# Second attention of a gated cross-attention block: joined value and ones blocks, later statistics, a finish split between VectorE and GpSimd

## The chip, the cores and the metric

The kernel runs on one core of a Trainium2 chip. The metric is the device time of one execution in microseconds. Three runs of the kernel before took 332.66, 333.69 and 334.71 us; the median is 333.69 us. The core's engines work from queues of their own and meet at semaphores: PE (TensorE) does matmuls and transposes into PSUM, DVE (VectorE) and ACT (ScalarE) read PSUM and SBUF, POOL (GpSimd) reads SBUF alone and issues the gathers, SP issues the other DMAs.

## The reference

16 sequences of 128 tokens with 128 features go through two layers. Each layer adds a gated cross-attention and then a gated mixing network. All is float32.

```python
x = x + tanh(g_xattn[0]) * xattn0(layernorm(x), ctx)       # 16 heads of 8, 77 keys, with biases
x = x + tanh(g_ffn[0])   * experts(layernorm(x))           # 8 experts, the best 2 per token
x = x + tanh(g_xattn[1]) * xattn1(layernorm(x), ctx, mask) # 16 heads of 8, 77 keys
x = x + tanh(g_ffn[1])   * channel_mixing(layernorm(x))

def xattn1(x, y, pad_mask, Wq, Wkv):
    q = (x @ Wq.T) split in heads;  k, v = (y @ Wkv.T) split in heads
    attn = softmax(where(pad_mask, q * d**-0.5 @ k.T, -1e9))
    return attn @ v, heads joined

def channel_mixing(x, W_r, W_k, W_v, mu_r, mu_k):
    xr, xk = mixes of x and x one token earlier
    return sigmoid(xr @ W_r.T) * (relu(xk @ W_k.T) ** 2 @ W_v.T)
```

The change lies in `xattn1` and in what surrounds it: the sum of the experts' rows ahead of it, the layer norm of its input and of its output, and the first half of the channel mixing behind it.

## The kernel before

One sequence is one tile: 128 tokens on the partitions. The order of the work is written out by hand, engine by engine, as a loop over slots t = 0 to 18 (`slots`, B + 3 of them for B = 16 tiles). In slot t different engines work on different tiles; `stage(t, k)` is true where tile t - k exists.

In slot t of the second attention (layer 1):

- PE computes the scores of tile t (L322, four groups of four heads), transposes the output of tile t - 2 (L332), transposes the shifted scores of tile t - 1 in ten chunks (L293), computes the query of tile t + 1 (L283, L287), and weighs tile t - 1 (L305). Of the 77 keys, 64 ("main") of two heads make a chunk of 128 rows, and the last 13 ("rest") of eight heads make another: eight main chunks and two rest chunks, in the groups REST, EVEN and ODD. `weigh` multiplies each with a block-diagonal block of values in `vbd` (32 columns) into one half of the PSUM bank, and again with a block of ones in `ones_bd` into the other half, which gives the denominators: 4 + 4 matmuls for each of three groups, 24 in all. In some slots fillers run first: `FILLS` and `keep_busy` multiply constants (L122) so that PE isn't idle.
- DVE takes the maxima of tile t - 1 in two halves (L447), then the reciprocal of the denominators of tile t - 3 (L479), subtracts the maxima in three parts (L487), and at the end of the slot waits for POOL's residual of tile t - 3 and takes its statistics (L453). Behind this come in some slots the combine of one tile of the experts' rows (L1598 twice, statistics L1603, aggregates L103), and aggregates for the mixing's norm.
- ACT reads the weighed output of tile t - 2 (L416), reads it again once transposed (L411, which waits for an earlier residual), applies the exponential in three pieces (L394), copies the query (L399, L403) and normalises tile t + 2 (L385). In even slots that waits for `experts_rstd`, which counts the finished pairs of tiles.
- POOL multiplies the heads of tile t - 3 with the reciprocals (L262), adds them to the residual (L265), builds the values of tile t (L231 main, L236 rest; behind the weighing of tile t - 2) and the keys of tile t + 1 (L223). Behind this, in `FINISH_SLOTS` 4, 7, 10 and 12, comes `finish`, the layer norm's factor and shift for a pair of tiles in five small operations (L106, the power L108, L1567, L113, L115), each waiting for the one ahead of it; in `GATHER_SLOTS` 0, 1, 3, 4, 6 to 9 two gathers by indirect DMA (L1556) of one tile's expert rows; and from slot 10 on the mixing's rstd (L106, L108) and eight normalised tiles (L1700).

PE can begin the scores of tile t + 1 when POOL has built its keys in slot t, ACT has its query, and DVE has subtracted the first two parts of tile t.

The tail is the channel mixing over five groups of tiles (4, 4, 4, 2, 2): transposes (L1730), keys (L1737), gates (L1744) and values (L1755) on PE; difference, mixes, square and gate on DVE (L1829, L1835, L1842, L1852, L1860); copies, relu and gate on ACT. `run` issues PE's part. Group 3 can be transposed when DVE has normalised tiles 12 to 15 (L1876).

In the setup POOL fills masks and zeroes `vbd` (L622). Ahead of the second attention POOL builds its first keys and values and then, in `first_half`, waits until the experts' rows of the first half are stored.

The program prints the functions in question here.

Of the kernel before, what the change touches and what calls it, by code (L numbers as in the profile page):

```python
# [14 lines left out]
P = 128  # L15
# [6 lines left out]
def flamingo_kernel(nc, x, ctx_768, mask_BxS_bk0, g_xattn, g_ffn, wq0, bq0, wk0, bk0, wv0, bv0, wo0, bo0,  # L22
# [18 lines left out]
    with ExitStack() as ctx:  # L41
# [29 lines left out]
        rest_mask = sb("rest_mask", [P, 8])  # L71
        ones_bd = sb("ones_bd", [P, 4, 32])
# [57 lines left out]
        vbd = sb("vbd", [P, 2, (CM + RG) * 32])  # L130
# [12 lines left out]
        def attention(layer, experts_rstd=None):  # L143
# [20 lines left out]
            oT_ready = s_("oT_ready")  # L164
            out_done = s_("out_done")
# [46 lines left out]

            def slots(eng, body, after):
                for t in range(B + 3):
                    body(t // 2, t % 2, t)
                    after(t)
# [10 lines left out]

            def build_values(pool, g, u):
                v = tile_vc[:, g, u, :, layer, :]
# [20 lines left out]
            def gpsimd(pool, before_values, after_slot):  # L250
                def body(g, u, t):
                    if stage(t, 3):

                        xt = tile_xs[:, g - 2 + u, 1 - u, :]
                        pool.wait_ge(out_read, t - 2)
                        if layer == 0:
                            pool.wait_ge(bias_added, t - 2)
                        else:

                            pool.wait_ge(recip_ready, t - 2)  # L260
                            heads = tmp[:, 1 - u, 0:D].rearrange("p (h d) -> p h d", h=H)
                            pool.tensor_tensor(heads, heads, rc[:, 1 - u, :].unsqueeze(2).to_broadcast([P, H, DH]),  # L262
                                               ALU.mult).then_inc(out_scaled, 1)
                            pool.wait_ge(out_scaled, t - 2)
                        pool.tensor_tensor(xt, xt, tmp[:, 1 - u, 0:D], ALU.add).then_inc(res_done, 1)  # L265
# [14 lines left out]
            def tensor(pe, before, scores_free, before_scores, after, before_out):  # L280
# [14 lines left out]

                def weigh(u, n):
                    for dst, first in ((o_ps, n == REST), (s_ps, False)):
# [11 lines left out]
                def body(g, u, t):  # L309
# [52 lines left out]
                    if stage(t, 1):  # L362

                        pe.wait_ge(vbd_ready, 2 * t)
                        if stage(t, 2):
                            pe.wait_ge(oT_ready, t - 1)
                            if layer == 1:
                                pe.wait_ge(out_read, t - 1)
                        for n in range(3):
# [74 lines left out]
            def vector(dve, after_shift, after):  # L444
# [5 lines left out]
                def statistics(g, u, t):  # L450

                    dve.wait_ge(res_done, t - 2)
                    dve.bn_stats(tile_bns[:, g - 2 + u, 1 - u, :], tile_xs[:, g - 2 + u, 1 - u, :]  # L453
                                 ).then_inc(stats, 1)
# [13 lines left out]
                def body(g, u, t):  # L468
# [6 lines left out]
                    if stage(t, 3) and layer == 1:  # L475
# [3 lines left out]
                        dve.reciprocal(rc[:, v, :], tmp[:, v, D:2 * D].rearrange("p (h d) -> p h d", d=DH)[:, :, 0]  # L479
# [12 lines left out]
                    if stage(t, 3):  # L492
                        statistics(g, u, t)
# [3 lines left out]
            return dict(build_first_keys=build_first_keys, build_first_values=build_first_values,  # L497
# [10 lines left out]
        with ExitStack() as su:  # L508
# [63 lines left out]
            with nc.Block() as block:  # L572
# [18 lines left out]
                def _(pool):  # L591
# [33 lines left out]
                    for i in range(2):  # L625
                        pool.tensor_copy(ones_bd[:, i, 2 * DH * i:2 * DH * i + 2 * DH], main_mask[:])
                        pool.tensor_copy(ones_bd[:, 2 + i, :].rearrange("p (h d) -> p h d", h=HG),
                                         rest_mask[:, HG * i:HG * i + HG].unsqueeze(2).to_broadcast([P, HG, DH]))
                    pool.wait_ge(yrep_ready, 2)
# [909 lines left out]
        def combining(moe, route):  # L1539
# [5 lines left out]
            powered = sem("c_powered")  # L1545
            POWERS = RSTD_STEPS + 2
            GATHER_SLOTS = (0, 1, 3, 4, 6, 7, 8, 9)
# [3 lines left out]
            class Pool:  # L1551
# [19 lines left out]

                def first_half(pool):
# [9 lines left out]
                def after_slot(pool, t):  # L1582
# [4 lines left out]
                    if t in FINISH_SLOTS:  # L1587
                        Pool.finish(pool, HB // 2 + FINISH_SLOTS.index(t))
# [3 lines left out]
            class Vector:  # L1592
# [16 lines left out]
                def combine(dve, b):  # L1609
# [5 lines left out]
                    if b % 2:  # L1615
                        Vector.aggregate(dve, b)

# [16 lines left out]
        def channel_mixing():  # L1634
# [88 lines left out]
            class Tensor:  # L1723
# [48 lines left out]
                def run(pe):  # L1772
# [153 lines left out]
        with nc.Block() as block:  # L1926
            @block.gpsimd
            def _(pool):
# [8 lines left out]
                pool.wait_ge(att0["pv_done"], B)  # L1937
                att1["build_first_values"](pool)
# [42 lines left out]
            def _(dve):  # L1981
# [7 lines left out]

                def after0(dve, t):  # L1990
# [10 lines left out]
                att1["vector"](dve, mixing["Vector"].after_shift, after1)  # L2001
# [32 lines left out]
```

## Time and profile before

| what | value |
|---|---|
| median of 3 runs | 333.69 us |
| time of the profiled execution | 332.76 us |
| its span | 331.0 us |
| mean granted TensorE clock | 0.99 |
| busy share PE, DVE, POOL, ACT | 90%, 71%, 58%, 46% |
| weighing on PE (L305), both kinds of block, both layers | 39.0 and 39.3 us busy |
| gathers on POOL (L1556), 32 | 31.2 us busy |

The page is one profiled execution. A busy share is an average over stages with different limits, and matmuls overlap, so a busy PE is not PE at its peak. The chain of waits follows the work that ended last back in time. The timeline lists instructions in order, with the idle time ahead of each and what ended it. PE's rows count records: one matmul of the weighing has two.

### The profile page before, as it was taken

Reading aid. Unit: us, or ns where it says so; the run is one execution under the profiler, and the core shown is the slowest. Engines: PE = TensorE matmul, PEld = TensorE weight load, DVE = VectorE, ACT = ScalarE, POOL = GpSimd, SP = SyncE. Lnnn points to the kernel's source line nnn. Section 1 sums busy time; section 2 is a strip of 40 time slices with the busy share of each in tenths; the row PEclk is TensorE's granted clock in tenths of the full one; section 3 lists DMA queues with packets and bytes.
Section 4 is the critical chain, followed back from the end, with each engine's and each line's share of the span. In section 5 each row is a group of like instructions: output and inputs, shape, how many; then the busy total and the mean of one; then the engine's idle time right before and its main releaser. Section 6 shows DMA issues by size and latency. Waiting matters only on the chain.

```text
span 331.0 us, 9155 instructions
## 1 busy us (share of the span) xinstructions
PE 298.7 (90%) x3120; PEld 227.6 (69%) x3120; DVE 235.0 (71%) x724; ACT 151.3 (46%) x420; POOL 193.1 (58%) x347
## 2 busy tenths in 40 slices
PE   3999798999999998898899999988999999999873
PEld 3577475776776777886677877755776767778662
DVE  0464587998898898777444547869859588677964
ACT  3542354453342343345455555554663636456421
POOL 8117763563486776377500027777687888995411
PEclk9999999999999999799999999999999999999979
DMA  4790399200000011111223324321000010000022
GB/s 115 195 305 24 129 441 406 102 2 0 3 19 24 18 34 45 57 63 64 79 74 85 87 76 136 99 69 34 13 25 18 18 34 2 0 5 3 0 63 63
DMA packets 27193, 25.06 MB, mean 76 GB/s; under 512 B 5316, under 2 KB 25485, under 8 KB 26637
## 3 DMA queue, kind: packets, MB, share of 16 engines
q1 hardware_dynamic: 25101, 20.28, 18.9%
q0 software_dynamic: 2048, 4.20, 4.3%
q8 instruction: 26, 0.43, 0.5%
q14 instruction: 18, 0.15, 0.1%
HBM read 9.92 MB, written 14.55 MB: 74 GB/s over the span
## 4 chain that ended last, share of the span: by engine, by line
PE 51%; DVE 14%; POOL 11%; issue 7%; ACT 6%; DMA 1%; SPq 0%; DVEq 0%; ACTq 0%; POOLq 0%
PE bank L305 10%; PE scores_ps L322 7%; PE bank L293 5%; POOL back L1556 5%; PE scores_ps L1471 4%; DVE mx L447 3%; DVE pr L487 3%; PE bank L1453 3%; ACT pT L394 2%; PE bank L122 2%; PE bank L283 2%; PE bank L287 2%; PE bank L1455 2%; PE bank L1454 2%; PE bank L1462 2%
## 5 line engine op out<-in xcount | busy, mean ns | idle before, releaser
L394 ACT ACTIVATE pT<-bank 128x512 f32<-128x512 f32 (+1 forms) x96 | 47.1, 530 | 48.4 <-PE bank L293 48.4
L1556 POOL DMA_INDIRECT back<-expert_rows,row_of x32 | 31.2, 976 | 42.8 <-DMA expert_rows<-w_sb 34.3
L447 DVE TENSOR_REDUCE mx<-scores_ps 128x8 f32<-128x616 f32 x64 | 47.8, 789 | 6.1 <-PE scores_ps L322 6.1
L487 DVE TENSOR_TENSOR pr<-scores_ps,mx 128x512 f32<-128x512 f32 (+1 forms) x96 | 49.6, 573 | 0.6
L293 PE MATMUL bank<-ident,pr 128*128 128x128 f32 x320 | 45.7, 276 | 0.2 <-DVE pr L487 0.2
L293 PEld LDWEIGHTS bank<-ident,pr 128*128 128x128 f32 x320 | 36.1, 141 | 7.3 <-issue 6.7
L305 PE MATMUL bank<-pT,ones_bd 128*32 128x128 f32 x768 | 39.0, 273 | 1.2 <-issue 1.2
L305 PE MATMUL bank<-pT,vbd 128*32 128x128 f32 x768 | 39.3, 277 | 0.0
L934 POOL DMA_INDIRECT expert_rows<-xrn,row_of x32 | 31.8, 993 | 8.0 <-issue 7.0
L1505 DVE TENSOR_TENSOR w_sb<-w_sb,bank 128x256 f32<-128x256 f32 x39 | 16.3, 419 | 26.4 <-ACT w_sb L1484 26.4
L322 PE MATMUL scores_ps<-kbd,work 32*128 32x308 f32 x256 | 31.0, 469 | 2.7 <-DVE pr L487 1.7
L265 POOL TENSOR_TENSOR xs<-xs,tmp 128x128 f32<-128x128 f32 x32 | 15.0, 468 | 30.6 <-ACT tmp L411 27.2
L1471 PE MATMUL scores_ps<-w2T,w_sb 128*128 x156 | 26.0, 289 | 1.8 <-ACT w_sb L1496 1.1
L1471 PEld LDWEIGHTS scores_ps<-w2T,w_sb 128*128 128x128 f32 x156 | 20.4, 190 | 9.6 <-issue 8.0
L305 PEld LDWEIGHTS bank<-pT,ones_bd 128*32 128x32 f32 x768 | 23.1, 110 | 1.5 <-issue 1.5
L1484 ACT ACTIVATE w_sb<-bank 128x256 f32<-128x256 f32 x39 | 15.0, 384 | 17.9 <-PE bank L1455 17.9
L305 PEld LDWEIGHTS bank<-pT,vbd 128*32 128x32 f32 x768 | 20.3, 109 | 4.0 <-issue 0.3
L223 POOL TENSOR_TENSOR kbd<-kT,quad_mask 128x308 f32<-128x308 f32 x32 | 22.7, 712 | 0.0
L122 PE MATMUL bank<-kT,ident 128*128 128x231 f32 x90 | 21.4, 369 | 0.0
L322 PEld LDWEIGHTS scores_ps<-kbd,work 32*128 32x128 f32 x256 | 13.5, 183 | 11.4 <-issue 8.4
L1496 ACT COPY w_sb<-bank 128x256 f32<-128x256 f32 x39 | 14.6, 374 | 14.6 <-PE bank L1462 14.4
L411 ACT COPY tmp<-bank 128x128 f32<-128x128 f32 (+1 forms) x32 | 10.5, 329 | 22.9 <-PE bank L332 20.3
(247 smaller groups left out, 646.0 us busy)
## 6 DMA issues: line engine op xcount, KB each, us to landing
expert_rows<-back SPq DMA_DIRECT2D x4, 2048.0 KB, 14.3
w_sb<-expert_rows SPq DMA_DIRECT2D x39, 64.0 KB, 1.8
expert_rows<-w_sb SPq DMA_DIRECT2D x39, 64.0 KB, 1.6
w_sb<-in_L_ffn_w_dram SPq DMA_DIRECT2D x4, 512.0 KB, 6.1
xs<-in_x_dram SPq DMA_DIRECT2D x4, 256.0 KB, 3.8
w_sb<-in_L_ffn_w_dram SPq DMA_DIRECT2D x4, 256.0 KB, 6.6
out_dram<-xs SPq DMA_DIRECT2D x3, 256.0 KB, 2.3
expert_rows<-xrn,row_of POOLq DMA_INDIRECT x32, 2.2
```

What stands on the lines that cost most here:

```text
L122: pe.matmul(ps[:, 0:FILL], ident[:], kT[:, 0, 0:3, :], start=True, stop=True)
L223: pool.tensor_tensor(kbd[:, u, :].rearrange("p (h k) -> p h k", h=HG), tile_kT[:, g, u, :].unsqueeze(1).to_broadcast([P, HG, S2]), quad_ma ...
L293: mm = pe.transpose(ps[:, P * i:P * i + P], pr[:, u, P * c:P * c + P], ident[:])
L305: mm = pe.matmul(dst[32 * j:32 * j + 32, :], left, pT[:, P * k:P * k + P], start=first, stop=(n == ODD), skip_group_check=True)
L322: mm = pe.matmul(scores_ps[:, 512 * r:512 * r + HG * S2], qT[rows, u, :], kbd[rows, u, :], start=True, stop=True)
L394: act.activation(pT[:, lo:lo + P * len(chunks)], ps[:, 0:P * len(chunks)], ACT.Exp, scale=SCALE).then_inc(pT_ready, 1)
L447: dve.tensor_reduce(max_parts(v)[1 + half], sc[:, RG // 2 * half:RG // 2 * half + RG // 2], AX.X, ALU.max).then_inc(max_ready, 1)
L487: dve.tensor_tensor(part, ps, m.unsqueeze(3).to_broadcast(list(part.shape)), ALU.subtract).then_inc(shifted, 1)
L934: pool.indirect_dma_start(xrow, bass.IndirectOffsetOnAxis(ap=row_of[:, b, k:k + 1], axis=0), xrn[:, b, :], None).then_inc(scattered[b // H ...
L1471: mm = pe.matmul(o_ps, ybT[:, b % 2, P * i:P * i + P], w2T[:, bass.ds(e, 1), i, :].rearrange("p a d -> p (a d)"), start=(i == 0), stop=(i ...
L1505: dve.tensor_tensor(yb[:, b % 2, :], sgb[:, b % 2, :], h_ps(b)[:, I:2 * I], ALU.mult).then_inc(y_ready, 1)
L1556: pool.indirect_dma_start(back[:, b, k, :], None, xrow, bass.IndirectOffsetOnAxis(ap=row_of[:, b, k:k + 1], axis=0)).then_inc(gathered[b % ...
```

## The change

The diff, without the lines that only pass something on:

```diff
+        rest_wide = sb("rest_wide", [P, 8, DH])
...
-        vbd = sb("vbd", [P, 2, (CM + RG) * 32])
+        vbd = sb("vbd", [P, 2, 2 * CM * 32])
...
+            def value_blocks(u):
+                blocks = vbd[:, u, :].rearrange("p (r e c w) -> p r e c w", r=2, e=2, w=32)
+                return blocks[:, 0].rearrange("p e c w -> p (e c) w"), blocks[:, 1]
+            def fill_ones(pool):
+                for u in range(2):
+                    main, rest = value_blocks(u)
+                    pool.tensor_copy(main[:, :, 2 * DH:], main_mask[:].unsqueeze(1).to_broadcast([P, CM, 2 * DH])
+                                     ).then_inc(ones_ready, 1)
+                    pool.tensor_copy(rest[:, :, :, 2 * DH:], ...).then_inc(ones_ready, 1)
+            def build_joined(pool, g, u):
+                v = tile_vc[:, g, u, :, layer, :]
+                main, rest = value_blocks(u)
+                pool.tensor_tensor(
+                    main[:, :, 0:2 * DH], v[:, 0, :].rearrange("p (c w) -> p c w", w=2 * DH),
+                    main_mask[:].unsqueeze(1).to_broadcast([P, CM, 2 * DH]), ALU.mult).then_inc(vbd_ready, 1)
+                pool.tensor_tensor(rest[:, :, :, 0:2 * DH], ..., ALU.mult).then_inc(vbd_ready, 1)
...
-                            heads = tmp[:, 1 - u, 0:D].rearrange("p (h d) -> p h d", h=H)
+                            heads = joined_heads(1 - u)
...
+                            xj = xt.rearrange("p (j a w) -> p a j w", j=RG, a=2)
+                            heads = heads.rearrange("p (a j) h d -> p a j (h d)", a=2)
+                            pool.tensor_tensor(xj, xj, heads, ALU.add).then_inc(res_done, 1)
...
+                def weigh_joined(u, n):
+                    for a in range(2) if n == REST else (n - EVEN,):
+                        for j in range(RG):
+                            left = vbd[:, u, 32 * (2 * j + a) + (CM * 32 if n == REST else 0):][:, 0:32]
+                            k = 8 + j // 2 if n == REST else 4 * a + j
+                            mm = pe.matmul(os_ps[32 * j:32 * j + 32, P * a:P * a + P], left, pT[:, P * k:P * k + P],
+                                           start=(n == REST and a == 0), stop=(n != REST), skip_group_check=True)
...
+                        if layer == 1:
+                            pe.wait_ge(ones_ready, 4)
...
-                    if stage(t, 3):
-                        statistics(g, u, t)
+                    if layer == 0 and stage(t, 3):
+                        statistics(t - 3)
+                    if layer == 1 and t >= 4:
+                        for b in range(t - 4 if t <= B else t - 3, t - 3 if t < B else t - 2):
+                            statistics(b)
...
+                def power(pool, p):
+                    cols = slice(2 * p, 2 * p + 2)
+                    pool.wait_ge(spread_ready, p - EARLY + 1)
+                    pool.tensor_tensor(rstd[:, cols], veps[:, cols], neg_half[:, cols], ALU.pow).then_inc(power_ready, 1)
...
                     if t in FINISH_SLOTS:
-                        Pool.finish(pool, HB // 2 + FINISH_SLOTS.index(t))
+                        Pool.power(pool, EARLY + FINISH_SLOTS.index(t))
...
+                    if b % 2 and b // 2 >= EARLY:
+                        Vector.spread(dve, b // 2)
+                def spread(dve, p):
+                    cols = slice(2 * p, 2 * p + 2)
+                    dve.wait_ge(joined, 2 * p + 2)
+                    dve.tensor_scalar(veps[:, cols], mv[:, cols, 1], LN_EPS, None, ALU.add).then_inc(spread_ready, 1)
+                def finish(dve, p):
+                    cols = slice(2 * p, 2 * p + 2)
+                    dve.wait_ge(power_ready, p - EARLY + 1)
+                    dve.tensor_tensor(rstd_valid[:, cols], rstd[:, cols], valid[:, cols], ALU.mult
+                                      ).then_inc(valid_ready, 1)
+                    dve.wait_ge(valid_ready, p - EARLY + 1)
+                    dve.scalar_tensor_tensor(shift[:, cols], mv[:, cols, 0], -1.0, rstd_valid[:, cols],
+                                             ALU.mult, ALU.mult).then_inc(experts_rstd, 1)
+                def after_shift(dve, t):
+                    if t - 1 in FINISH_SLOTS:
+                        Vector.finish(dve, EARLY + FINISH_SLOTS.index(t - 1))
...
                         Tensor.gates(pe, n)
+                        if n == 1:
+                            keep_busy(pe, pbank(5), 8)
...
                 pool.wait_ge(att0["pv_done"], B)
+                att1["fill_ones"](pool)
                 att1["build_first_values"](pool)
```

In words. In the second attention each block of `vbd` now holds 16 columns of values and 16 columns of ones; the ones are written once. A chunk is multiplied once, and its 32 rows of output are 16 of heads and 16 of denominators. The rest chunks need eight blocks and not four, so a tile has 16 matmuls. The statistics of tile t - 3 move from the end of slot t to that of slot t + 1, and in slot 16 two tiles are taken, and one in each of slots 17 and 18. For the last four pairs of tiles the finish is split: DVE adds the epsilon right behind the combine, POOL does the power alone in the same slots as before, and DVE does the two products in slots 5, 8, 11 and 13, behind the subtractions. In the tail PE gets eight fillers of constants between the gates of group 1 and the transposes of group 3.

## Rows read from the trace of the kernel before

**Rows 1.** Chain of waits in order of time, slots 1 and 2: start us, us, what.

```profile
229.40 1.45 PE bank L305 x48
...
235.42 0.46 POOL vbd L231
```

**Rows 2.** Timeline of POOL, slot 4: start us, us, engine, line, operation, tiles.

```profile
241.00 0.70 POOL L223 TENSOR_TENSOR kbd<-kT,quad_mask 128x308 f32<-128x308 f32 x1
...
242.09 0.72 POOL L108 TENSOR_TENSOR rstd<-veps,neg_half 128x2 f32<-128x2 f32 x1
...
243.85 1.08 POOL L1556 DMA_INDIRECT back<-expert_rows,row_of  x1 [0.17 <-issue]
...
246.21 0.43 POOL L262 TENSOR_TENSOR tmp<-tmp,rc 128x128 f32<-128x128 f32 x1
```

**Rows 3.** Timeline of POOL: slots 6, 8 and 9, 12, 17.

```profile
250.20 0.41 POOL L262 TENSOR_TENSOR tmp<-tmp,rc 128x128 f32<-128x128 f32 x1 [1.48 <-DVE rc L479]
...
262.19 0.41 POOL L262 TENSOR_TENSOR tmp<-tmp,rc 128x128 f32<-128x128 f32 x1
...
264.84 0.99 POOL L1556 DMA_INDIRECT back<-expert_rows,row_of  x1 [0.15 <-issue]
...
267.10 0.41 POOL L262 TENSOR_TENSOR tmp<-tmp,rc 128x128 f32<-128x128 f32 x1
...
283.66 0.41 POOL L262 TENSOR_TENSOR tmp<-tmp,rc 128x128 f32<-128x128 f32 x1
...
304.30 0.74 POOL L262 TENSOR_TENSOR tmp<-tmp,rc 128x128 f32<-128x128 f32 x1 [2.43 <-DVE rc L479]
```

**Rows 4.** Waits from 222.6 us on: us in total, times, longest us.

```profile
DVE bns L453 <- POOL xs L265: 15.5, 12, 3.5
...
POOL tmp L262 <- DVE rc L479: 7.7, 4, 2.8
```

**Rows 5.** Timeline of PE: first matmuls of slots 2, 3, 13 and 16.

```profile
230.77 0.80 PE L322 MATMUL scores_ps<-kbd,work 32*128 32x308 f32 x8
...
235.24 0.80 PE L322 MATMUL scores_ps<-kbd,work 32*128 32x308 f32 x8
...
288.15 0.80 PE L322 MATMUL scores_ps<-kbd,work 32*128 32x308 f32 x8
...
301.91 0.66 PE L1730 MATMUL scores_ps<-ident,xrn 128*128 128x128 f32 x4
```

**Rows 6.** Timeline of PE; windows: length, busy (count), granted clock, DMA share, GB/s.

```profile
248.65 1.83 PE L122 MATMUL bank<-kT,ident 128*128 128x231 f32 x8
...
250.00:252.00 2.00, 1.43 (x11) 1.00 0.00 0
...
311.99 1.05 PE L1744 MATMUL bank<-w_rT,vc 128*128 128x128 f32 x8
...
315.58 0.44 PE L1730 MATMUL bank<-ident,xrn 128*128 128x128 f32 x2 [2.54 <-DVE xrn L1876]
...
316.69 1.27 PE L1755 MATMUL bank<-w_vT,vc 128*128 128x128 f32 x8 [0.67 <-DVE vc L1852]
...
319.47 1.80 PE L1744 MATMUL scores_ps<-w_rT,vc 128*128 128x128 f32 x8
...
318.00:320.00 2.00, 2.00 (x5) 0.50 0.00 0
```

**Rows 7.** Page, DVE: busy, mean ns | idle before; last row: its timeline.

```profile
L447 DVE TENSOR_REDUCE mx<-scores_ps 128x8 f32<-128x616 f32 x64 | 47.8, 789 | 6.1 <-PE scores_ps L322 6.1
...
L487 DVE TENSOR_TENSOR pr<-scores_ps,mx 128x512 f32<-128x512 f32 (+1 forms) x96 | 49.6, 573 | 0.6
...
300.53 0.24 DVE L479 RECIPROCAL rc<-tmp 128x16 f32<-128x16 f32 x1
```

**Rows 8.** Timeline: ACT in slot 10, POOL ahead of the first gather.

```profile
276.53 0.49 ACT L385 ACTIVATE work<-xs,shift,rstd_valid 128x128 f32<-128x128 f32 x1 [0.20 <-POOL shift L115]
...
196.33 1.03 POOL L1556 DMA_INDIRECT back<-expert_rows,row_of  x1 [34.32 <-DMA expert_rows<-w_sb]
```

More of the change, by code:

```diff
@@ L211, in max_parts, with joined_heads, joined_sums @@
                 return m, m[:, 0:RG // 2], m[:, RG // 2:RG]
+            def joined_heads(u):
+                return tmp[:, u, :].rearrange("p (b s h d) -> p b s h d", b=CM, s=2, h=2)[:, :, 0]
+            def joined_sums(u):
+                return tmp[:, u, :].rearrange("p (b s h d) -> p b s h d", b=CM, s=2, h=2)[:, :, 1, :, 0]
             def slots(eng, body, after):
@@ L226, in build_keys @@
                     quad_mask[:, 0, :].unsqueeze(2).to_broadcast([P, HG, S2]), ALU.mult).then_inc(kbd_ready, 1)
+            def value_blocks(u):
[6 more added lines that the diff above has]
+                                     ).then_inc(ones_ready, 1)
+                    pool.tensor_copy(rest[:, :, :, 2 * DH:],
+                                     rest_wide[:].rearrange("p (c h) d -> p c (h d)", c=4).unsqueeze(1).to_broadcast(
+                                         [P, 2, 4, 2 * DH])).then_inc(ones_ready, 1)
+            def build_joined(pool, g, u):
[4 more added lines that the diff above has]
+                    main_mask[:].unsqueeze(1).to_broadcast([P, CM, 2 * DH]), ALU.mult).then_inc(vbd_ready, 1)
+                pool.tensor_tensor(
+                    rest[:, :, :, 0:2 * DH], v[:, 1, :].rearrange("p (e c w) -> p e c w", e=2, w=2 * DH),
+                    rest_wide[:].rearrange("p (c h) d -> p c (h d)", c=4).unsqueeze(1).to_broadcast(
+                        [P, 2, 4, 2 * DH]), ALU.mult).then_inc(vbd_ready, 1)
             def build_values(pool, g, u):
+                if layer == 1:
+                    build_joined(pool, g, u)
+                    return
                 v = tile_vc[:, g, u, :, layer, :]
@@ L294, in transpose_chunks @@
                     mm.then_inc(pT_done, 1)
+                def weigh_joined(u, n):
[5 more added lines that the diff above has]
+                                           start=(n == REST and a == 0), stop=(n != REST), skip_group_check=True)
+                    return mm
                 def weigh(u, n):
+                    if layer == 1:
+                        return weigh_joined(u, n)
                     for dst, first in ((o_ps, n == REST), (s_ps, False)):
@@ L448, in max_half, with statistics @@
                                       AX.X, ALU.max).then_inc(max_ready, 1)
[L450 to L454, printed above, removed]
+                def statistics(b):
+                    dve.wait_ge(res_done, b + 1)
+                    dve.bn_stats(tile_bns[:, b // 2, b % 2, :], tile_xs[:, b // 2, b % 2, :]).then_inc(stats, 1)
                 def divide(u, t):
@@ L628, in _ @@
                                          rest_mask[:, HG * i:HG * i + HG].unsqueeze(2).to_broadcast([P, HG, DH]))
+                    pool.tensor_copy(rest_wide[:], rest_mask[:].unsqueeze(2).to_broadcast([P, 8, DH]))
                     pool.wait_ge(yrep_ready, 2)
```

23 lines of the change are left out of this document (17 added, 6 removed).

## The prediction

> **What bounds the kernel now.** I read the page first (busy shares, the chain that ended last), then the chain in order of time, the timelines of POOL and PE slot by slot, the waits, and last the tail. The page names PE as the busiest engine, but that is an average. From 222.6 us, where the second attention begins, its slots are of three kinds. In slots 1 to 3 PE works back to back, with 48 weighing records at the end of each slot, and POOL's builds wait for their end [rows 1]. Slots 4 to 12 are POOL's: from one slot's scaling (L262) through residual and builds into two gathers, in four slots with a finish ahead of them, and straight into the next L262. From 262.19 to 267.10 that is 4.91 us without idle time [rows 2, 3]. In this stretch DVE's statistics stand 15.5 us behind POOL's residual, and POOL's scaling 7.7 us behind DVE's reciprocal [rows 4], of which 1.48 us, at 250.20, lie in POOL's run itself [rows 3]. From slot 13 on POOL has no gather and PE is the bound again, up to 301.91 [rows 5]. In the tail PE and DVE alternate. Behind a wait of 2.54 us that ends at 315.58 PE runs at the lower clock, 1.2 GHz: the granted share of 318 to 320 is 0.50, and gates that took 1.05 us take 1.80 [rows 6].
>
> **The weighing.** A tile has 24 matmuls, 48 records, 1.45 us in the chain [rows 1]. Joined blocks leave 16, or 32 records: 1.45 x 32/48 = 0.97, so 0.48 us less for each of 16 tiles. That would be 7.7 us if PE were the bound everywhere; in slots 4 to 12 it buys only slack.
>
> **POOL, slots 3 to 12.**
> (a) POOL's run starts at the end of slot 2's weighing (235.42, [rows 1]). Two weighings are shorter by then: 0.96 us.
> (b) A finish fills the time from the end of kbd (241.70) to the gather (243.85), 2.15 us; without one that gap is 0.15, as before the gather of 264.84: 2.0 us [rows 2, 3]. Only the power stays, 0.72 and a gap of 0.1, so about 0.85. That saves 1.15 in each of slots 4, 7, 10 and 12; 3.45 before slot 12.
> (c) The wait of 1.48 goes, since DVE no longer waits for the same slot's residual; two waits of this kind of 0.2 and 0.3 us should go with it. 2.0 us.
> Against these stand new operand shapes in POOL's four elementwise operations, which no row shows. On 128x128 elements L262 takes 0.41 and L231 0.46 [rows 1, 3]. Bounds: nothing, and 0.33 us for each, since the longest such operation of the stretch took 0.74, at 304.30 [rows 3]. I take the distance of the two near rows, 0.05, once a slot: 0.45 by slot 12.
> So slot 12 starts at 283.66 - (0.96 + 3.45 + 2.0 - 0.45) = 277.7 [rows 3], and kbd of tile 13 is ready 2.4 us later, at 280.1.
>
> **DVE between.** A slot with a combine holds two maxima and three subtractions (0.79 and 0.57 each by the page, 3.3 less their overlap, so 3.0), a reciprocal, statistics and 1.0 to 1.3 us of combine: about 4.5 [rows 7]. The change adds one small operation before a power and two behind it, each at most the 0.24 of a reciprocal on 128x16 [rows 7]. This fits under 4.9 except in slot 11, where finish, combine and aggregates meet (5.6); the fillers of slot 12 on PE take that up. Behind DVE's new wait for the power stand its statistics and the next maxima. The power runs a slot earlier, so only the last pair's is near: it ends at 280.1 + 0.85 = 280.95.
>
> **What is late next: ACT.** It normalises tile 14 in slot 12 and needs that pair. Before, POOL delivered inside the slot; in slot 10 ACT waited 0.20 us for it [rows 8]. Now DVE delivers behind slot 13's subtractions: 280.95 + 0.55 = 281.5, the normalise 0.5, the copy of oT 0.35, so PE can transpose the output at 282.4. It would be there at 280.2 + 0.7. That is a new stall of 1.5 us in slot 13. The same in slot 11 costs about 0.8, again ahead of fillers and beside POOL.
>
> **PE from slot 13.** It starts with kbd at 280.2 and started at 288.15 [rows 5]: 7.95 earlier. Slot 13 gives 0.48 and takes 1.5; slots 14, 15 and 16 give 0.48 each; some 0.2 goes where slot 16 meets DVE's subtractions. 7.95 - 1.0 + 1.45 - 0.2 = 8.2, and 0.4 more when the last output's transposes, which hang on PE, set DVE going: 8.6 us.
>
> **The tail.** Eight fillers are 16 records; 8 records took 1.83 us, so 3.7. They begin behind the gates, 311.99 + 1.05 = 313.04, and end at 316.7 (clock times of before). The transposes of 315.58 come 1.1 us late, the values of 316.69 come 0.45 late [rows 6]. In return the next keys and gates run at 2.4 GHz: 0.75 less for the gates, as much for the keys, 1.5 together. DVE's mix moves back by 1.1, but its next wait is for the keys. I take 1.0 us of gain; bounds 1.6 (the delay is hidden) and -3.7 (the clock falls all the same and the fillers take twice as long).
>
> **At nothing.** The four copies of ones stand ahead of the 34.32 us in which POOL waits for stored blocks [rows 8]; without that cover they cost 4 x 0.45. The wider memset and the copy of rest_wide lie ahead of another wait of POOL's in the setup, and cost 0.45 together if it is gone. PE's wait for the ones is long met. Layer 0 keeps its code.
>
> **Sum.** 8.6 + 1.0 = 9.6 us. The profiled execution took 332.76 us (331.0 of span, 1.76 around it): 323.2. The median of the runs lies 0.93 above it: 324.1. I take 323.6.
>
> **A rule against the change.** From 250 to 252 us PE was busy for 1.43 of 2 us and kept the full clock; the loss comes only behind the wait that ends at 315.58 [rows 6]. A PE slot was 4.47 us [rows 5] and becomes 4.0, in POOL's 4.9, which is more than that busy share, so by the row the sum has no term for the clock and stays 323.6. The Trainium skill (TensorE: Matmul & The Clock Gate, Part 4: PE-mode transpose) says that a transpose does not count as PE activity for the clock gate. By it the change takes away just the activity that counts; the sum would be that of rival 3. The trace shows no fall inside the attention and so does not decide it.
>
> **Rivals.**
> 1. POOL gives the gain back by meeting DVE. Before, DVE stood waiting while POOL did its residual [rows 4]; now it works through those moments. L262 at 304.30, beside a DVE operation with two inputs in SBUF, took 0.74 and not 0.41 [rows 3]. One such meeting (0.33) and 0.1 for shapes in each of 9 slots make 3.9 us: 327.5. Against it: 262.19 and 267.10 show 0.41 in slots where DVE works too. The Trainium skill (SBUF — State Buffer, Who interferes with whom) names this same mechanism: such a DVE operation and a POOL operation that reads SBUF block each other.
> 2. The tail loses: 326 if the fillers' delay stays and nothing is won, 328.3 at the bound of -3.7. For it: they run 1.1 us past the work that they wait for. Against it: PE never idles then.
> 3. Slower: the clock halves in slots 3 to 12. By 1.80/1.05 PE's 4.0 us become 6.9 [rows 6], 2.0 above POOL's 4.9. Five such slots eat the 9.6 and ten give 323.6 + 20 = 344; it decides from the fifth on. Against it: the full clock of 250 to 252.
> 4. The late finish costs nothing and the fillers' delay is hidden: 1.5 + 0.6 better, 321.5.
> 5. The change doesn't do what it says for the statistics, because DVE stays behind POOL through the gathers: (c) is lost, 325.6.
>
> **Chances.** Forecast, 321.8 to 325.8 and with 5 in it, 0.58; rival 1 0.15; rival 2 0.10; rival 4 0.10; rival 3 0.04; something not seen 0.03. The range 320.6 to 327.8 takes in 4, 5 and most of 1 and 2. No change and a change can be told apart here from about 1%, 3.3 us: faster by more 0.91, within it 0.05, slower 0.04.
>
> **What would show it.** Right: POOL's scaling of slot 12 near 277.7, with no idle time ahead of slot 6's; the power alone between kbd and gather; 32 weighing records in 0.97 us; ACT's normalise of slot 12 over 1 us late, and for DVE; a granted clock of 1.0 through the tail. Wrong: POOL operations of 0.6 us show rival 1, a lower clock before the tail rival 3. If POOL idles in slots 4 to 12 by over half a microsecond each, it was not the bound, and the prediction is wrong at its root.

## The result and the profile after

The changed kernel took 322.67 us (median of 4 runs, 321.66 to 322.86), the kernel before 333.31 (4 runs, 332.66 to 334.71). The ratio is 0.967, with a 95% interval of 0.963 to 0.971: 10.6 us faster. Forecast were 323.6 us, 9.7 below that median of before. The profiled execution took 322.72 us, 10.0 less than that of before.

| | before | after |
|---|---|---|
| span, us | 331.0 | 320.9 |
| first scores of the second attention, us | 222.59 | 222.86 |
| from there to slot 16, us | 79.32 | 70.82 |
| slot 16 to the end of the span, us | 29.09 | 27.22 |

So 8.5 us come out of the attention and 1.9 behind slot 16; what lies ahead is 0.3 longer. There the change adds little: POOL's four copies of ones take 0.28 us each and are followed by a wait of 35.84 us for stored blocks. That starting point wanders by more than 0.3 from run to run (220.96 to 225.33 us in the profiles below), so small effects are read from these two stretches, and the medians of whole runs stand beside them.

The stretch of the attention wanders a little too, and early: slots 2 to 4 together take 12.5 to 13.1 us in the nine kernels with joined blocks, though many of their edits act later. Three of them differ in the tail alone (after, u_tail, a_tail5). Their attention lasts 70.82, 70.89 and 70.69 us, but from slot 5 to slot 16 all three take 50.03. For edits that act behind slot 4 this shorter stretch is given as well.

The page after, engine rows (busy time, share, instructions) and the groups of the new weighing and of the old one, which only layer 0 still uses:

```profile
PE 292.0 (91%) x2880; PEld 222.3 (69%) x2880; DVE 238.2 (74%) x736; ACT 151.2 (47%) x420; POOL 193.2 (60%) x336
...
L360 PE MATMUL bank<-pT,ones_bd 128*32 128x128 f32 x384 | 19.8, 273 | 0.4 <-issue 0.4
...
L345 PE MATMUL bank<-pT,vbd 128*32 128x128 f32 x512 | 17.7, 276 | 0.0
```

PE's busy share is 91%, before 90%: it says nothing of the 10 us. The lines keep the names of the program; in the changed kernel L345 weighs, L387 transposes the output, L377 takes the scores, L232 builds the keys, L300 scales, L306 adds the residual and L1639 is the power. The chain of waits in order of time (start us, us, what), with slot 2's weighing and the part of slot 13 where PE waits:

```profile
233.69 1.01 PE bank L345 x32
```

```profile
280.38 0.68 POOL rstd L1639
...
281.08 0.19 DVE rstd_valid L1697
...
281.29 0.23 DVE shift L1700
...
281.94 0.36 ACT oT L473
...
282.35 0.45 PE bank L387 x2
```

ACT's timeline between them, with its idle time in brackets:

```profile
281.55 0.49 ACT L442 ACTIVATE work<-xs,shift,rstd_valid 128x128 f32<-128x128 f32 x1 [0.80 <-DVE shift L1700]
```

The weighing is 32 records in 1.01 us (1.45 in [rows 1]). The other two show the chain that had been forecast for slot 13: the power, DVE's two products, ACT's copy of oT behind its normalise, and only then PE's transposes.

POOL after, slots 4, 5, 6 and 12 (start us, us, engine, line, operation):

```profile
240.68 0.70 POOL L232 TENSOR_TENSOR kbd<-kT,quad_mask 128x308 f32<-128x308 f32 x1
241.34 0.72 POOL L1639 TENSOR_TENSOR rstd<-veps,neg_half 128x2 f32<-128x2 f32 x1
242.25 1.03 POOL L1620 DMA_INDIRECT back<-expert_rows,row_of  x1 [0.19 <-issue]
...
247.03 0.41 POOL L300 TENSOR_TENSOR tmp<-tmp,rc 128x128 f32<-128x128 f32 x1
```

```profile
277.94 0.42 POOL L300 TENSOR_TENSOR tmp<-tmp,rc 128x128 f32<-128x128 f32 x1
```

Against [rows 2] the power stands alone between kbd and the gather: 241.34 to 242.25 with its gap. L300 of slot 6, at 247.03, has no wait, against 1.48 us in [rows 3]. Slot 12 starts at 277.94. Counted as in the kernel before, whose first scores were 0.27 us earlier, that is 277.67 (times "on the old clock" below are of this kind); forecast was 277.7, from 283.66.

The waits from 222 us on (who waited for whom: us in total, times, longest):

```profile
DVE mx L504 <- PE scores_ps L377: 5.3, 8, 1.9
...
POOL tmp L300 <- DVE rc L535: 4.1, 2, 2.6
...
ACT work L442 <- DVE shift L1700: 1.8, 2, 1.0
...
DVE bns L510 <- POOL xs L306: 0.8, 3, 0.4
```

DVE's statistics wait 0.8 us for POOL, not 15.5 [rows 4]; DVE now waits for PE's scores, 5.3 us in all and 1.6 before. PE's slots and the tail:

```profile
281.07 0.80 PE L377 MATMUL scores_ps<-kbd,work 32*128 32x308 f32 x8
282.35 0.44 PE L387 MATMUL bank<-ident,oT 128*128 128x128 f32 x2 [0.48 <-ACT oT L473]
```

```profile
303.51 1.05 PE L1833 MATMUL bank<-w_rT,vc 128*128 128x128 f32 x8
304.40 3.29 PE L123 MATMUL scores_ps<-kT,ident 128*128 128x231 f32 x16
307.53 0.38 PE L1819 MATMUL bank<-ident,xrn 128*128 128x128 f32 x2
308.23 1.16 PE L1844 MATMUL bank<-w_vT,vc 128*128 128x128 f32 x8 [0.33 <-DVE vc L1943]
...
310.09 1.05 PE L1833 MATMUL scores_ps<-w_rT,vc 128*128 128x128 f32 x8
```

```profile
308.00:310.00 2.00, 1.77 (x10) 1.00 0.00 0
```

In slot 13 PE waits 0.48 us for oT. In the tail the 16 filler records end at 307.69, and the transposes come 4.02 us behind the gates' start, 3.59 in [rows 6]; but the values come 4.72 behind it, and 4.70 there, so the delay is gone one step later. The gates of group 2 take 1.05 us at a granted clock of 1.00 (2.4 GHz), against 1.80 in [rows 6].

### The profile page after: what moved, and what is told of

Read it like the earlier page. It is cut to its first block, busy times and chain, and to the rows that moved or that the text cites. A ratio compares the mean times of both kernels' runs of the same rounds, so it can differ in the third digit from the quotient of the medians.

```text
span 320.9 us, 8676 instructions
## 1 busy us (share of the span) xinstructions
PE 292.0 (91%) x2880; PEld 222.3 (69%) x2880; DVE 238.2 (74%) x736; ACT 151.2 (47%) x420; POOL 193.2 (60%) x336
## 4 chain that ended last, share of the span: by engine, by line
PE 49%; DVE 15%; issue 6%; ACT 6%; POOL 6%; SPq 5%; DMA 2%; DVEq 0%; ACTq 0%; POOLq 0%
PE scores_ps L377 7%; PE bank L336 6%; PE bank L360 5%; PE bank L345 4%; DVE mx L504 4%; PE scores_ps L1531 3%; PE bank L123 3%; DVE pr L543 3%; ACT pT L451 2%; PE bank L326 2%; PE bank L330 2%; PE bank L1513 2%; SPq L1470 2%; SPq L1463 2%; PE bank L387 1%
## 5 line engine op out<-in xcount | busy, mean ns | idle before, releaser
L377 PE MATMUL scores_ps<-kbd,work 32*128 32x308 f32 x256 | 28.9, 469 | 2.1 <-DVE pr L543 2.0
L308 POOL TENSOR_TENSOR xs<-xs,tmp 128x128 f32<-128x128 f32 x16 | 7.4, 460 | 29.3 <-ACT tmp L468 27.2
L232 POOL TENSOR_TENSOR kbd<-kT,quad_mask 128x308 f32<-128x308 f32 x32 | 22.4, 703 | 0.1
L1513 PE MATMUL bank<-w1l,xbh 128*128 x39 | 19.0, 488 | 1.9 <-DVE xbl L1572 1.1
L360 PE MATMUL bank<-pT,ones_bd 128*32 128x128 f32 x384 | 19.8, 273 | 0.4 <-issue 0.4
L360 PE MATMUL bank<-pT,vbd 128*32 128x128 f32 x384 | 20.0, 277 | 0.2 <-issue 0.2
L377 PEld LDWEIGHTS scores_ps<-kbd,work 32*128 32x128 f32 x256 | 12.3, 182 | 9.6 <-issue 7.6
L345 PE MATMUL bank<-pT,vbd 128*32 128x128 f32 x512 | 17.7, 276 | 0.0
```

What stands on the lines that cost most here:

```text
L345: mm = pe.matmul(os_ps[32 * j:32 * j + 32, P * a:P * a + P], left, pT[:, P * k:P * k + P], start=(n == REST and a == 0), stop=(n != REST), ...
L360: mm = pe.matmul(dst[32 * j:32 * j + 32, :], left, pT[:, P * k:P * k + P], start=first, stop=(n == ODD), skip_group_check=True)
L377: mm = pe.matmul(scores_ps[:, 512 * r:512 * r + HG * S2], qT[rows, u, :], kbd[rows, u, :], start=True, stop=True)
L1513: pe.matmul(h_ps(b), xbh[:, b % 2, :], wl, start=True, stop=False)
```

## The experiments

Two tables hold what the traces and runs say; each experiment follows. "Attention" is from the first scores to slot 16, "rest" from there to the end of the span, both of the profiled execution. A name with u_ is the changed kernel with one part undone, one with only_ is the kernel before with one part put in. The four u_ kernels ran on one chip beside the kernel before; so did only_joined, the two without fillers and a_early on a second, and the other four on a third. The changed kernel itself ran apart from all of them, so a difference of its median from theirs is less sure than the ratios. Where a whole run is set against an expectation, mind the intervals: at 0.7% either way they are 2.3 us wide on each side.

| kernel | joined | split finish | later statistics | tail fillers | median us | attention | rest |
|---|---|---|---|---|---|---|---|
| before | | | | | 333.28 to 333.80 | 79.32 | 29.09 |
| only_joined | x | | | | 332.54 | 78.38 | 28.88 |
| only_split | | x | | | 330.14 | 76.11 | 29.16 |
| only_late | | | x | | 330.47 | 76.77 | 29.16 |
| u_late | x | x | | x | 325.83 | 74.30 | 27.27 |
| u_split | x | | x | x | 326.63 | 76.46 | 27.20 |
| u_joined | | x | x | x | 327.07 | 74.62 | 27.46 |
| u_tail | x | x | x | | 324.13 | 70.89 | 28.85 |
| after | x | x | x | x | 322.67 | 70.82 | 27.22 |

| kernel, on top of before or after | median us | ratio to before, 95% | attention | rest |
|---|---|---|---|---|
| b_nofill: before without fillers | 334.50 | 0.996 to 1.004 | 80.83 | 30.04 |
| a_nofill: after without fillers | 321.83 | 0.955 to 0.965 | 69.83 | 27.31 |
| a_early: after, two powers earlier | 321.05 | 0.956 to 0.964 | 69.90 | 27.24 |
| a_tail5: after, five tail fillers | 322.88 | 0.966 to 0.975 | 70.69 | 27.21 |
| a_best: three edits together | 321.66 | 0.962 to 0.972 | 67.96 | 28.96 |

**The weighing put back (u_joined).**

```diff
-                    if layer == 1:
-                        return weigh_joined(u, n)
...
-                            heads = joined_heads(1 - u)
+                            heads = tmp[:, 1 - u, 0:D].rearrange("p (h d) -> p h d", h=H)
```

> The changed kernel with the weighing of before (24 matmuls a tile, separate ones); split finish, later statistics and tail fillers stay. Theory A (POOL sets slots 4 to 12, so PE's saving counts only in slots 1 to 3 and 13 to 16): 0.44 us in seven slots come back, 322.7 + 3.1 = 325.8 us. Rival B (with the other three parts in, PE works without a gap from slot 5 on, so every tile's saving counts): 15 to 16 tiles by 0.44, 322.7 + 6.8 = 329.5 us.

Measured: 327.07 us (325.91 to 328.62), ratio 0.983 (0.975 to 0.991), so 4.4 us back; 3.8 us of it in the attention. The median lies between the two numbers and its interval holds both; the trace's 3.8 us fits neither 3.1 nor 6.8. PE's timeline shows two neighbouring slots, here and then in the changed kernel:

```profile
255.41 0.80 PE L367 MATMUL scores_ps<-kbd,work 32*128 32x308 f32 x8
...
259.88 0.80 PE L367 MATMUL scores_ps<-kbd,work 32*128 32x308 f32 x8
```

```profile
253.47 0.80 PE L377 MATMUL scores_ps<-kbd,work 32*128 32x308 f32 x8
...
257.51 0.80 PE L377 MATMUL scores_ps<-kbd,work 32*128 32x308 f32 x8
```

They are 4.47 us apart with no wait of PE's, as slots 2 and 3 were [rows 5], while the changed kernel has 4.04 between the same slots 7 and 8. The full 0.44 comes back in nine slots (1, 2, 5 to 9, 12 and 14) and half of it in slot 15. It does not in slots 3 and 4, where PE of the changed kernel waits 0.38 us for DVE, nor in 10, 11 and 13; in 11 and 13 it waits for ACT's copy of oT. Slots 5 to 9 and 12 alone give 2.6 us. So the statement that PE's saving is slack in slots 4 to 12 is wrong for the changed kernel.

**The joined blocks alone (only_joined)**, the kernel before with that edit.

> The kernel before with the joined value and ones blocks alone; finish, statistics and tail stay as before. Theory (POOL sets slots 4 to 12 of the kernel before, so PE's saving is worth nothing there): slots 1 to 3 and 13 to 16 give 0.44 us each, 333.3 - 3.0 = 330.3 us, and S6 to S13 keep their distance of 37.1 us within 0.5. Rival (PE sets the slots even before): 333.3 - 6.8 = 326.5 us.

Measured: 332.54 us (10 runs), ratio 0.998 (0.994 to 1.002): no difference that can be told; in the trace 0.9 us of the attention. (The profiled execution was the fastest of the ten, 2.2 us under the median.) From the first scores of slot 6 to those of slot 13 it takes 36.7 us (before 37.1), as the theory had it. Its count for the rest was too high: slot 3 gave nothing, and slot 13 took half a microsecond more. The waits say why:

```profile
DVE bns L510 <- POOL xs L306: 15.5, 13, 3.7
...
PE scores_ps L377 <- DVE pr L543: 5.9, 9, 1.3
```

DVE stands behind POOL's residual for 15.5 us as before, and PE now waits 5.9 us for DVE's subtractions, 0.8 before. The same edit is worth 0.9 us first and 3.8 us last.

**The whole finish back on POOL (u_split).**

```diff
-                        Pool.power(pool, EARLY + FINISH_SLOTS.index(t))
+                        Pool.finish(pool, HB // 2 + FINISH_SLOTS.index(t))
```

> The changed kernel with the whole finish on POOL again (slots 4, 7, 10, 12), the rest stays. Theory A: POOL is the bound and has 0.6 us of slack by slot 13, so 4 x 1.15 - 0.6 come back less the 1.0 us of ACT's late finish that goes: 322.7 + 3.0 = 325.7 us. Rival B (PE is the bound in these slots, POOL only beside it): under 1.5 us, 324 at most.

Measured: 326.63 us (326.46 to 327.53), ratio 0.981 (0.974 to 0.988), 4.0 us back. The profiled execution was the slowest of the four, 0.9 us above the median, and its attention is 5.6 us longer. That rules out rival B, whose 324 us lie outside the interval too; theory A's 325.7 us lie within it, but the trace shows more than its 3.0. ACT's waits:

```profile
ACT work L442 <- POOL shift L116: 5.3, 2, 3.1
```

POOL's finish of slot 12 ends at 285.04, and ACT's normalise has waited 2.26 us for it, and 3.05 us in slot 10. Behind it stands the copy of oT, and PE's transposes with it: slots 11 and 13 last 7.0 and 7.9 us, 5.8 and 5.2 in the changed kernel. The finish thus costs twice: as POOL's time, and as lateness on ACT's queue once PE is ahead of POOL. The split finish, which had been charged with a new stall, removes a larger one.

**The split finish alone (only_split).**

> The kernel before with the split finish alone. POOL loses 1.15 us in each of four slots and sets slots 4 to 12: theory 4.6 us less 1.0 for ACT's late finish, 333.5 - 3.6 = 329.9 us. Rival (the statistics still tie DVE to POOL's residual and POOL to DVE's reciprocal, so POOL waits where it saved): 2 us or less, 331.7 us.

Measured: 330.14 us (328.21 to 332.54), ratio 0.989 (0.983 to 0.995); 3.2 us of the attention. The theory's number was 3.6. (The profiled execution was the slowest of the four, 2.4 us above the median.) The loop between POOL and DVE keeps its share, 8.5 us of DVE's behind POOL's residual, and POOL's 1.48 us in slot 6 as in [rows 3]:

```profile
DVE bns L498 <- POOL xs L300: 8.5, 10, 1.9
```

**The statistics at the old place (u_late).**

```diff
-                    if layer == 0 and stage(t, 3):
-                        statistics(t - 3)
...
+                    if stage(t, 3):
+                        statistics(t - 3)
```

> The changed kernel with the statistics of tile t - 3 at the end of slot t again, the rest stays. Theory A: term (c), 2.0 us: 324.7 us. Rival B: DVE is tied to POOL's residual in each slot, and the maxima of every slot come late, so PE waits in each gathered slot too: 3.5 us or more, 326.2. A third possibility is that nothing changes, 322.7, if POOL's earlier residual has removed the wait anyway.

Measured: 325.83 us (324.86 to 326.85), ratio 0.978 (0.971 to 0.986), 3.2 us back, 3.5 in the attention. The median lies between theory A (2.0) and rival B (3.5 and more), and the interval holds both; the trace is B's. The waits:

```profile
DVE bns L510 <- POOL xs L306: 8.3, 11, 2.1
```

POOL's residual holds DVE 8.3 us in 11 waits, and slots 6, 7 and 9, which have gathers, take 5.08, 4.53 and 5.08 us, not 4.03. POOL's own wait of 1.48 us in slot 6 is there again.

**The later statistics alone (only_late).**

> The kernel before with the later statistics alone. Theory: the 1.5 to 2.0 us of POOL's waits for DVE go, 331.7 us. Rival (POOL's full finish then reaches ACT ever later against PE, as in u_split, where ACT waited 3.1 us for it): nothing gained, 333.5 us.

Measured: 330.47 us, ratio 0.990 (0.987 to 0.994); 2.6 us of the attention where 2.0 had been taken. (The profiled execution was the slowest of the ten, 2.2 us above the median.) The rival's mechanism is there too, ACT's wait for POOL's late shift. PE waits up to 1.0 us for the copy of oT behind it, and slots 11 and 13 become 0.45 and 0.94 us longer, less than the other slots gain:

```profile
ACT work L430 <- POOL shift L116: 3.5, 2, 1.8
```

**Without the tail's fillers (u_tail).**

> The changed kernel without the eight fillers in the tail. Theory A as predicted: 1.0 us back, 323.7 us. By the two traces, read since: 1.65 us back, 324.3 us, with the granted clock again at 0.5 over the keys and gates of group 2. If the clock holds without them: 0.4 us better, 322.3 us.

Measured: 324.13 us (323.88 to 324.94), 1.5 us back, and in the trace 1.6 us, all behind slot 16. The granted clock (length, busy, clock):

```profile
308.00:310.00 2.00, 2.00 (x9) 0.50 0.00 0
```

```profile
306.47 0.44 PE L1819 MATMUL bank<-ident,xrn 128*128 128x128 f32 x2 [2.53 <-DVE xrn L1967]
...
309.31 1.92 PE L1826 MATMUL scores_ps<-vc,w_kT 128*128 128x512 f32 x2
```

Behind a wait of 2.53 us ahead of the transposes the granted clock falls to 0.50, and the keys of group 2 take 1.92 us, against 1.02 in the changed kernel.

**Five tail fillers (a_tail5).**

```diff
-                            keep_busy(pe, pbank(5), 8)
+                            keep_busy(pe, pbank(5), 5)
```

> The changed kernel with five fillers in the tail and not eight. The fillers ended at 307.5 in the trace of the changed kernel, DVE had the two tiles ready at about 307.1, so five (0.6 us each pair of records fewer, 1.1 us in all) leave PE 0.7 us idle. Theory (eight delay the transposes by 0.4 us): 0.3 us gained, 322.4 us, clock still 1.0. Rival (the last three are what holds the clock): the keys of group 2 at 1.9 us again, 323.7 us.

Measured: 322.88 us (322.44 to 324.52), and 27.21 us behind slot 16 against 27.22. No gain, and no loss: the clock held over an idle time of 0.59 us.

```profile
306.92 0.44 PE L1819 MATMUL bank<-ident,xrn 128*128 128x128 f32 x2 [0.59 <-DVE xrn L1967]
```

The transposes come 0.43 us earlier against the gates than with eight fillers, and the end does not move. The delay of eight was off the path, so the 0.3 us of the theory had nothing to come from. (Six records fewer took 1.17 us less, 3.29 to 2.12.)

**Without the fillers inside the attention (b_nofill, a_nofill).** `FILLS` of layer 1 from `{1: 2, 6: 4, 9: 3, 12: 2, 14: 1}` to `{1: 2}`.

> The kernel before without PE's fillers of the second attention in slots 6, 9, 12 and 14 (10 of constants, 4.8 us of PE time). Theory (POOL and DVE set these slots): under 1.5 us gained, 332 to 333.3 us. Rival (PE is the bound): 4 us or more, 329 us. If the fillers hold the clock, the granted clock falls inside the attention and the time grows to 336 us or more.

> The changed kernel without the same fillers. PE works there without a gap from slot 5 on, but POOL builds the keys of tile 13 only 0.7 us before PE takes them. Theory of two bounds close together: PE falls back on POOL, and of 4.7 us only 0.7 and what slot 14 gives, 0.6, come out: 321.4 us. Rival (PE alone is the bound): 322.7 - 4.5 = 318.2 us. If the clock falls without them: 325 us or more.

Before: 334.50 us (10 runs), ratio 1.000 (0.996 to 1.004), the attention 1.5 us longer. Two parts of the expectation meet: nothing is gained by freeing PE, and the clock falls. But the time is neither number: 336 us and more would be a ratio of 1.007, outside the interval.

```profile
250.87 1.29 PE L367 MATMUL scores_ps<-kbd,work 32*128 32x308 f32 x8 [2.31 <-DVE pr L531]
```

```profile
250.00:254.00 4.00, 3.13 (x19) 0.82 0.00 0
254.00:258.00 4.00, 4.00 (x65) 0.75 0.14 37
...
270.00:274.00 4.00, 4.00 (x59) 0.62 0.14 36
```

PE idles for 2.31 us ahead of slot 6 and the granted clock drops behind it, again in slot 9 behind 1.99 us. In windows of 2 us it reads 0.50, that is 1.2 GHz, from 254 to 256 and from 270 to 272. After: 321.83 us (320.16 to 322.74), 1.0 us less in the attention and 0.7 from slot 5 on, of 4.7 us of fillers taken away. The theory of two bounds had said 1.3; the rival's 4.5 did not come. At the heads of slots 9 and 10 PE now stands idle for 0.83 and 0.74 us. The clock stays at 1.00, even where PE is busy for 2.15 of 4 us:

```profile
270.00:274.00 4.00, 2.15 (x25) 1.00 0.00 0
```

**The last two powers a slot earlier (a_early).**

```diff
-            FINISH_SLOTS = (4, 7, 10, 12)
+            FINISH_SLOTS = (4, 7, 9, 11)
```

> The changed kernel with the last two powers one slot earlier (slots 4, 7, 9, 11), so that DVE's products come in slots 10 and 12 and ACT does not wait for them. Theory (the late finish costs PE 0.5 us in slot 13 and some 0.3 in slot 11): 0.6 to 0.9 us gained, 321.9 us, and ACT's normalise of tiles 12 and 14 without a wait. Rival (POOL's keys of tile 13 then come 0.7 later and take the gain): 322.7 us.

Measured: 321.05 us (320.83 to 322.02), ratio to before 0.960 (0.956 to 0.964), against 0.967 for the change itself. The attention is 0.9 us shorter than in the changed kernel, but 0.5 of this lies in slots 3 and 4, ahead of the edit; from slot 5 on it is 0.4 us. Slots 11 and 13 lose 0.27 and 0.54 us, and slots 10 and 12 take back 0.17 and 0.25. So the theory's 0.6 to 0.9 us shows in the two slots it named, and part of it is taken back beside them. ACT's normalises of slots 10 and 12 follow their predecessors without a wait:

```profile
268.37 0.51 ACT L442 ACTIVATE work<-xs,shift,rstd_valid 128x128 f32<-128x128 f32 x1
...
278.11 0.51 ACT L442 ACTIVATE work<-xs,shift,rstd_valid 128x128 f32<-128x128 f32 x1
```

This has the lowest median of the case, but a_nofill, which ran beside it, has the same ratio of 0.960. The intervals of a_early and of the changed kernel overlap, so the 1.6 us between their medians are less sure than the 0.4 of the stretch.

**Three edits together (a_best).** Early powers, no fillers, and

```diff
-                    if 11 <= t < 15:
-                        Pool.normalise(pool, 2 * (t - 11))
+                    if 12 <= t < 16:
+                        Pool.normalise(pool, 2 * (t - 12))
```

> The changed kernel with three edits: the last two powers a slot earlier (as in a_early), no fillers of PE in slots 6, 9, 12 and 14 (as in a_nofill), and POOL's eight normalised tiles for the mixing in slots 12 to 15, not 11 to 14, which takes 1.6 us off POOL ahead of tile 13's keys. Theory (PE and POOL are two bounds close together, so PE's work pays only when POOL's goes too): the second attention from the first scores to the mixing's first transposes takes 68.2 us, was 70.8; 320.1 us in all. Rival (the gains of the two edits do not add, DVE's 4.6 to 5.6 us slots are the third bound): 69.5 us and 321.3 us. If the clock falls: 324 us.

Measured: 321.66 us (320.89 to 324.45), ratio 0.967 (0.962 to 0.972). The attention lasts 67.96 us, as the theory had it (68.2), 2.9 less than in the changed kernel. But the rest lasts 28.96 us and not 27.2: 1.7 us are given back at once.

```profile
291.04 1.58 POOL L1789 TENSOR_SCALAR xrn<-xs,mv,rstd 128x128 f32<-128x128 f32 x2
...
292.63 0.41 POOL L300 TENSOR_TENSOR tmp<-tmp,rc 128x128 f32<-128x128 f32 x1
```

```profile
293.61 0.29 DVE L510 BATCH_NORM_STATS2 bns<-xs 128x6 f32<-128x128 f32 x1 [2.53 <-POOL xs L306]
```

The two tiles normalised in slot 15 stand ahead of the residual of slot 16, and DVE's statistics wait 2.53 us for it ahead of the mixing, 0.61 in a_early. Counted from the first scores POOL starts that L300 at 70.25 us, and at 70.27 in a_early: PE had become faster, POOL's work up to there had not become less. The expectation had looked for the price in the attention only. No run has the third edit by itself.

## Why the prediction was right, point by point

**The size.** 8.6 + 1.0 = 9.6 us had been forecast; the profiled executions give 10.0, of which 8.74 lie from the first scores to slot 17 (82.79 to 74.05), and 1.6 behind it, less 0.3 ahead. Slot 17 is taken at its transposes, 305.38 before and 296.91 after. The mechanism and the sum held; several terms were off, and that they cancel is luck. PE came to slot 13 0.6 us later than forecast and lost 1.0 less there, and POOL's terms hide two more errors of this kind.

**The weighing.** 0.48 us a tile by the ratio of records; 0.44 measured (1.45 to 1.01, and slots of 4.47 and 4.03).

**POOL's run.** (a), (b), (c) and the shapes put slot 12 at 277.7, measured 277.67. From slot to slot on the old clock, POOL's L300 is 0.62 us early in slot 4, where (a) said 0.96: POOL itself, not the weighing, had become the last there. The three slots behind a finish give 1.23, 0.89 and 1.33, together 3.45, just as (b) said. The rest, (c) less the shapes, gives 1.92 against 2.0 - 0.45. The 0.05 us a slot for the shapes is there against the slots in which POOL met nobody: L258 takes 0.46, its predecessor L236 took 0.41. But in slots 5 and 8 to 11 the kernel before took 0.47 for L236 and 0.74 to 0.75 for the keys, beside DVE's combine, and there the new shapes cost nothing. L300 still takes 0.41. Single edits bear on (b) and (c) as well: later statistics alone gave 2.6 us of the attention, the split finish alone 3.2.

**At nothing.** The four copies of ones and the setup cost nothing that shows, as forecast.

**Where it was wrong: "it buys only slack" in slots 4 to 12.** That is true of the kernel before (only_joined: no difference that can be measured) and false of the changed one (u_joined: 3.8 us, 2.6 of them in slots 5 to 9 and 12). Once POOL's run is 6 us shorter, PE is the tighter bound from slot 5 to 16, where it waits only 0.26 and 0.48 us, both for ACT. POOL stands close behind: without 4.7 us of fillers only 0.7 to 1.0 came out (a_nofill). The attention was measured for all eight combinations of the three edits: singly the edits give 0.9, 3.2 and 2.6 us, 6.7 together by addition, and 8.5 in fact; undone singly they take 3.8, 5.6 and 3.5, 12.9 by addition. The prediction added its terms in one order and gave PE's saving no part in slots 4 to 12; the total came out right since it followed POOL, which PE with its saving could just keep up with.

**PE at slot 13.** Forecast 280.2 by POOL's keys; measured 281.07, or 280.8 on the old clock. PE itself was the last, the keys had been there since 280.38. This step stood on the wrong bound.

**ACT.** The late finish is there: the chain of slot 13 is the one that was written down, and ACT waited 0.80 us in slot 12 and 1.01 in slot 10. Only its price was too high: PE waits 0.48 us in slot 13 and not 1.5, since it came 0.6 later and the power ended on time, and 0.26 in slot 11 and not 0.8. In a_early both waits are gone, and slots 13 and 11 are 0.54 and 0.27 us shorter. What the prediction missed is that POOL's full finish would have been later still (u_split).

**The tail.** Forecast 1.0, measured 1.6, with the undone edit (u_tail) and with the two traces. Two causes. The fillers take 3.29 us and not 3.7 (each record beyond the eight of [rows 6] 0.18 us, not 0.23) and begin 0.9 us behind the gates' start, not 1.05, so the transposes are 0.43 late and not 1.1. And that delay is off the path: the values are as early as before, and with five fillers nothing changes (a_tail5). The upper bound of 1.6, with its reason, was right. The gates' 0.75 us and 0.9 for the keys (1.92 to 1.02) make it up.

**The rivals.** 1, POOL meeting DVE: POOL's operations on 128x128 stay at 0.41 to 0.50 us in slots 3 to 12, so it did not come; DVE paid instead (last section). 2, the tail loses: no, u_tail. 3, the clock: the granted clock is 1.0 through the attention. The Trainium skill (TensorE: Matmul & The Clock Gate, Part 4: PE-mode transpose) says that a transpose is not counted as PE activity in the same way; no run here isolates transposes. What b_nofill shows is that the kernel before was near such a fall: its fillers kept PE from idle times of 2.0 and 2.3 us that do bring the clock down. 4, half of it came: the fillers' delay is hidden (a_tail5), the late finish costs 0.4 us and not nothing (a_early). 5, the statistics change nothing: no, only_late and u_late.

## What to carry to other kernels

Where two engines are nearly balanced, the price of an edit is not its own: measure it first and last. An edit that gave nothing to be measured by itself (joined blocks, ratio 0.998) gave 3.8 us of the attention once the other bound had moved. And follow a gain to the next stage: three edits that took 2.9 us off the attention lost 1.7 us at once behind it, where POOL's queue had been given two more operations ahead of the one that DVE needed. And a finishing pass counts by when the queue behind it can start, not by its own time: the same five small operations cost 3.2 us or 5.6 us, depending on who was waiting.

## What the runs showed of the hardware

DVE paid for working beside POOL where POOL did not. DVE adds the epsilon, an operation on 128x2, four times in the changed kernel. Three of them with what POOL was doing (start us, us):

```profile
235.84 0.70 POOL L232 TENSOR_TENSOR kbd<-kT,quad_mask 128x308 f32<-128x308 f32 x1
236.14 0.42 DVE L1692 TENSOR_SCALAR veps<-mv 128x2 f32<-128x2 f32 x1
...
263.70 0.46 POOL L306 TENSOR_TENSOR xs<-xs,tmp 128x128 f32<-128x128 f32 x1
263.73 0.45 DVE L1692 TENSOR_SCALAR veps<-mv 128x2 f32<-128x2 f32 x1
...
273.11 0.46 POOL L306 TENSOR_TENSOR xs<-xs,tmp 128x128 f32<-128x128 f32 x1
273.34 0.24 DVE L1692 TENSOR_SCALAR veps<-mv 128x2 f32<-128x2 f32 x1
```

The same small operation takes 0.42, 0.45 and 0.24 us, and each time it ends 0.01 to 0.02 us behind the POOL operation that was running when it began: 236.56 and 236.54, 264.18 and 264.16, 273.58 and 273.57. The fourth, at 249.17, does so too (249.59 and 249.57). POOL's operations keep their 0.46 and 0.70 us. The Trainium skill (SBUF — State Buffer, Who interferes with whom) says that a DVE and a GpSimd instruction that both want the shared port pair block each other, and that the order of issue decides which one waits. These four agree, with the wait on DVE's side.

The combine's products on 128x128 agree only in part. One that began at 234.46, just ahead of POOL's residual, took 0.63 us; in the kernel before, with POOL idle at 234.83, it took 0.34. But at 272.04 it took 0.34 as well, in the middle of a power of POOL's (271.57 to 272.63) that it did not have to sit out.

The clock's fall inside the attention of the kernel before was new to me: there PE idled for 2.31 and 1.99 us once its fillers were gone (b_nofill), and 1.2 GHz followed, as it did behind 2.53 us in the tail (u_tail). In the changed kernel without them (a_nofill) PE was idle for 1.85 us of the four from 270 to 274 in shorter pieces, the longest marked one 1.00 us, and the clock stayed at 2.4 GHz.
